# Probabilities times values as one float32 product per block, in place of three passes on high and low parts

**Profiler page.** One profiled execution on the slowest core, in us unless ns is written; L12 is line 12 of the kernel. 1 busy time (PEld: TensorE's weight loads), 2 busy tenths in 40 slices (PEclk: granted clock), 3 DMA queues, 4 the chain that ended last, 5 costly groups with the idle time before them and its releaser, 6 DMA issues.

```text
span 1527.7 us, 30089 instructions
## 1 busy us (share of the span) xinstructions
PE 1500.7 (98%) x10112; PEld 1378.8 (90%) x10112; DVE 1316.0 (86%) x2661; ACT 699.8 (46%) x1894; POOL 487.6 (32%) x331
## 2 busy tenths in 40 slices
PE   6998999999999999999999999999999999999998
PEld 5888899999999999999999999999999999998887
DVE  6767999999999999999999999999999988889564
ACT  5664444444444444444444444444444444445441
POOL 0112333333333333333333333333333333332000
PEclk9999999999999999999999999999999999999999
DMA  6111111110011111111001111111110000000011
GB/s 238 52 47 40 35 34 34 35 34 20 32 35 34 34 34 34 34 34 34 29 22 34 34 34 34 34 34 34 34 34 20 32 18 17 17 9 1 14 45 52
DMA packets 25765, 55.81 MB, mean 37 GB/s; under 512 B 2704, under 2 KB 3472, under 8 KB 25744
## 3 DMA queue, kind: packets, MB, share of 16 engines
q1 hardware_dynamic: 25744, 55.53, 11.0%
HBM read 51.33 MB, written 4.19 MB: 36 GB/s over the span
## 4 chain that ended last, share of the span: by engine, by line
PE 96%; DVE 2%; ACT 1%; DMA 0%; issue 0%; POOL 0%; ACTq 0%
PE ps L287 28%; PE ps L288 28%; PE ps L289 28%; PE ps L460 4%; PE ps L389 4%; PE ps L453 2%; PE ps L295 1%; PE ps L446 1%; PE ps L342 0%; DVE pT_lo L730 0%; DVE bn L692 0%; DVE qT_lo L730 0%; DMA x<-x_in 0%; DVE rope_s L889 0%; DVE x L812 0%; DVE scales L737 0%
## 5 line engine op out<-in xcount | busy, mean ns | idle before, releaser
L1019 POOL TENSOR_TENSOR rope_c<-rope_c,rope_s 128x512 f32<-128x512 f32 x128 | 164.5, 1285 | 478.3 <-DVE rope_s L889 478.3
L287 PE MATMUL ps<-xs_hi,w_hi 128*128 128x256 f32 x1024 | 290.3, 284 | 0.0
L288 PE MATMUL ps<-xs_hi,w_lo 128*128 128x256 f32 x1024 | 290.3, 284 | 0.0
L289 PE MATMUL ps<-xs_lo,w_hi 128*128 128x256 f32 x1024 | 290.3, 283 | 0.0
L646 ACT ACTIVATE probs<-ps,nmax 128x128 f32<-128x128 f32 (+1 forms) x512 | 208.5, 424 | 73.4 <-DVE nmax L916 73.2
L287 PE MATMUL ps<-w_hi,oT_hi 128*128 (+2 forms) x576 | 233.8, 406 | 0.9 <-DVE oT_lo L730 0.9
L288 PE MATMUL ps<-w_hi,oT_lo 128*128 (+2 forms) x576 | 226.0, 392 | 0.0
L289 PE MATMUL ps<-w_lo,oT_hi 128*128 (+2 forms) x576 | 225.6, 392 | 0.0
L529 ACT ACTIVATE xs_hi<-xT 128x1024 fp32r (+1 forms) x64 | 68.1, 1064 | 302.1 <-PE ps L289 302.1
L287 PEld LDWEIGHTS ps<-xs_hi,w_hi 128*128 128x128 f32 x1024 | 197.3, 193 | 0.0
L288 PEld LDWEIGHTS ps<-xs_hi,w_lo 128*128 128x128 f32 x1024 | 197.2, 193 | 0.0
(11 more groups left out here) (101 smaller groups left out, 3375.9 us busy)
## 6 DMA issues: line engine op xcount, KB each, us to landing
codes<-w_codes SPq DMA_DIRECT2D x64, 320.0 KB
scales<-w_scales SPq DMA_DIRECT2D x64, 320.0 KB
out<-x SPq DMA_DIRECT2D x8, 512.0 KB, 2.8
x<-x_in SPq DMA_DIRECT2D x1, 2560.0 KB, 13.6
xT<-f_weights SPq DMA_DIRECT2D x7, 320.0 KB, 6.3
codes<-f_weights SPq DMA_DIRECT2D x7, 320.0 KB
x<-x_in SPq DMA_DIRECT2D x3, 512.0 KB, 4.9
cosq<-cos_q SPq DMA_DIRECT2D x1, 128.0 KB, 13.0
```

The costliest lines, as they stand in the source:

```text
L287: pe.matmul(ps, a_hi, b_hi, start=first, stop=False, skip_group_check=True)
L288: pe.matmul(ps, a_lo, b_hi, start=False, stop=False, skip_group_check=True)
L289: return pe.matmul(ps, a_hi, b_lo, start=False, stop=last, skip_group_check=True)
L1019: pool.tensor_tensor(q, q, rope_s[:, 2 * b:2 * b + 2, :], ALU.add).then_inc(rope_done[b], 1)
```

**Old kernel.**

| what | value |
|---|---|
| median of three runs | 1529.59 us (1529.53 to 1530.19) |
| span of the profiled execution | 1527.7 us |
| TensorE (PE) busy | 1500.7 us, 98% of the span |
| VectorE (DVE) busy | 1316.0 us, 86% |
| ScalarE (ACT) busy | 699.8 us, 46% |
| GpSimd (POOL) busy | 487.6 us, 32% |
| share of TensorE in the chain that ended last | 96% |
| low parts of the probabilities on VectorE, 128x512 | 680 ns least, 681 ns median |
| a pass of probabilities and values on TensorE, 128x512 | 389 ns median, 192 of each of the three kinds |

**Computes.**

```
q = _rope(hidden @ dequant(q)); k = _rope(hidden @ dequant(k)); v = hidden @ dequant(v)
k, v = repeat(k, 4), repeat(v, 4)            # over the heads
scores = einsum('bhqd,bhkd->bhqk', q, k) * scale + causal_mask
attn   = softmax(scores)
out    = einsum('bhqk,bhkd->bhqd', attn, v)   # the product that is changed
return out @ dequant(o)
```

**Change tried.** The transposed probabilities and the values are copied from PSUM once, in float32, by the same ScalarE instructions that wrote the high parts. The low parts on VectorE are gone, and each block is one float32 matmul. The two buffers of tokens that the first feed-forward stage kept in the place of the probabilities are now buffers of their own. Waits on the low parts are now waits on the copies.

```diff
-        pT_hi = sb("pT_hi", [P, 3, 512], F32R)
-        pT_lo = sb("pT_lo", [P, 3, 512], F32R)
+        pT = sb("pT", [P, 3, 512])
+        fx0_hi = sb("fx0_hi", [P, 2 * D], F32R)
+        fx0_lo = sb("fx0_lo", [P, 2 * D], F32R)
...
-        v_hi = sb("v_hi", [P, HALVES, HD], F32R)
-        v_lo = sb("v_lo", [P, HALVES, HD], F32R)
+        v = sb("v", [P, HALVES, HD])
...
@@ TensorE, values(i, t)
                 for kc in range(t + 1):
                     k = (0 if t == 0 else 1 + kc)
-                    pe.wait_ge(ptl_done[k], n)
-                    mm = split_product(y_ps[t][:, :], (v_hi[:, kc, :], v_lo[:, kc, :]),
-                                       (pT_hi[:, k, :], pT_lo[:, k, :]), kc == 0, kc == t)
+                    pe.wait_ge(pt_copied[k], n)
+                    mm = pe.matmul(y_ps[t][:, :], v[:, kc, :], pT[:, k, :], start=kc == 0, stop=kc == t,
+                                   skip_group_check=True)
                 mm.then_inc(o_done[t], 1)
@@ ScalarE, item
-                split_hi(v_hi[:, :, :], kv_ps[:, :].rearrange("p (t k) -> p t k", t=HALVES)[:, :, P:S], vh_done)
+                split_hi(v[:, :, :], kv_ps[:, :].rearrange("p (t k) -> p t k", t=HALVES)[:, :, P:S], v_copied)
...
-                    split_hi(pT_hi[:, k, :], s_ps[:, k * 512:(k + 1) * 512], pth_done[k])
+                    split_hi(pT[:, k, :], s_ps[:, k * 512:(k + 1) * 512], pt_copied[k])
@@ VectorE, item
-                dve.wait_ge(vh_done, n)
-                split_lo(v_lo[:, :, :], kv_ps[:, :].rearrange("p (t k) -> p t k", t=HALVES)[:, :, P:S],
-                         v_hi[:, :, :], vl_done)
...
-                for k in range(3):
-                    dve.wait_ge(pth_done[k], n)
-                    split_lo(pT_lo[:, k, :], s_ps[:, k * 512:(k + 1) * 512], pT_hi[:, k, :], ptl_done[k])
```

More of the change, by code:

```diff
@@ L127, in build @@
         hg = rope_c[:, :, :].rearrange("p t n -> p (t n)")[:, 0:2 * ER]
-        fx_hi = [pT_hi[:, 0:2, :].rearrange("p t n -> p (t n)"), xs_hi[:, :, :].rearrange("p c t -> p (c t)")]
-        fx_lo = [pT_lo[:, 0:2, :].rearrange("p t n -> p (t n)"), xs_lo[:, :, :].rearrange("p c t -> p (c t)")]
+        fx_hi = [fx0_hi[:, :], xs_hi[:, :, :].rearrange("p c t -> p (c t)")]
+        fx_lo = [fx0_lo[:, :], xs_lo[:, :, :].rearrange("p c t -> p (c t)")]
         hT_hi, hT_lo = oT_hi[0:KC, 0, :], oT_lo[0:KC, 0, :]
@@ L177, in build @@
         mulk_done = sem("mulk_done")
-        vl_done = sem("vl_done")
-        ptl_done = [sem(f"ptl{k}_done") for k in range(3)]
+        v_copied = sem("v_copied")
+        pt_copied = [sem(f"pt{k}_copied") for k in range(3)]
         qtl_done, ktl_done = sem("qtl_done"), sem("ktl_done")
@@ L184, in build @@
         exp_done = [sem("exp0_done"), sem("exp1_done")]
-        vh_done, xsh_done = sem("vh_done"), sem("xsh_done")
-        pth_done = [sem(f"pth{k}_done") for k in range(3)]
+        xsh_done = sem("xsh_done")
         qth_done, kt_copied, kth_done = sem("qth_done"), sem("kt_copied"), sem("kth_done")
@@ L386, in scores @@
                     pe.wait_ge(kt_copied, n)
-                    need(pe, ptl_done[0], i)
+                    need(pe, pt_copied[0], i)
                     for h in range(REP):
@@ L394, in scores @@
                 pe.wait_ge(ktl_done, n)
-                need(pe, ptl_done[1], i)
-                need(pe, ptl_done[2], i)
+                need(pe, pt_copied[1], i)
+                need(pe, pt_copied[2], i)
                 for h in range(REP):
@@ L432, in project_kv @@
                 need(pe, ktl_done, j)
-                need(pe, vl_done, j)
+                need(pe, v_copied, j)
                 for t in range(HALVES):
@@ L465, in values @@
                 n = value(pe, i + 1)
-                pe.wait_ge(vl_done, n)
+                pe.wait_ge(v_copied, n)
                 need(pe, acc_done[t], i)
```

**Effect.** New time over old: 1.0215, so slower.

The kernel after the change takes 1562.37 us (median of four runs, 1561.36 to 1563.60) against 1529.56 us before, a ratio of 1.0215 with a 95% interval of 1.0201 to 1.0229: 32.8 us or 2.1% slower. The profiled execution went from 1527.7 to 1560.2 us.

The account below looks back on a forecast made before the run. The prediction took TensorE to bound the kernel where the change acts: 1529.6 us plus 36 us for 192 longer blocks, minus 2.5 us coming back, gives 1563 us, 8 times in 10 between 1557 and 1568 us.

Parts of the forecast that it names:

- TensorE bounds the long stretch, so the price of a block goes to the end: From 200 to 1390 us TensorE is busy for all 1190.00 us, so its change per block reaches the end almost whole.
- A float32 product of 512 columns costs about 0.87 us, a little less if part of it is fixed: Each of 192 blocks goes from 0.68 us to about 0.87 us (0.85 to 0.89), costing 0.17 to 0.21 us more.
- VectorE's low parts buy nothing in the long stretch: From 200 to 1390 us VectorE, busy for 1077.76 us, has slack, so dropping its low parts saves nothing there.
- At the first item the low parts lie in the chain, and 2 to 2.5 us come back: At the first item, dropping 1.89 us of low parts returns about 2, at most 2.5 us; longer blocks hide there.
- A fraction of a microsecond at the last item: At the last item, a fraction of a microsecond may come back from dropping VectorE's low parts.
- The other side: Float32 instructions of 512 columns cost about 0.23 us; 0.46 us blocks save 43 us. Faster by over 0.2%: chance 0.04.
- the 36 us of the sum: Likeliest added TensorE time of all 192 blocks, within 33 to 40 us.
- the credit at the ends: Time coming back at the first and last items, entered in the sum as 2.5 us.

**Why the prediction was right, and where it was off.**

The prediction was 1563 us, between 1557 and 1568, slower with a chance of 0.94. The kernel took 1562.37 us, 32.8 us or 2.15% more than before (interval 2.01 to 2.29%). Its terms:

- **TensorE bounds the long stretch, so the price of a block goes to the end.** Right. TensorE was busy for all of 1210 us from 200 to 1410 us after the change, as in the same stretch before. In a kernel before the change with only two of the three split passes, the whole took 1490.1 us in place of 1529.6 us, and an item fell by 0.66 us for three passes of 0.228 us.
- **A float32 product of 512 columns costs about 0.87 us, a little less if part of it is fixed.** Right in its mechanism, a little too high in its size. It is 0.86 us, 0.43 us for each of its two instructions. It was worked out from float32 products of 128 columns at 0.222 us by four times the columns, and a little of those 0.222 us doesn't grow: from 128 to 512 columns the price grew by 0.638 us, 1.66 ns per column, which leaves about 0.01 us per product, an estimate from these two prices. The added time per block was 0.178 us, inside the 0.17 to 0.21 us of the sum, and 64 items of 0.534 us make 34.2 us, not 36. The Trainium skill, page "FP8 and Floating Point Precision", section "TensorE Precision Notes", says that true float32 takes four passes through the array, high and low parts each with each. The trace agrees roughly: 0.86 us is 3.8 times the 0.228 us of a float32r pass, and the hand-made split had needed three.
- **VectorE's low parts buy nothing in the long stretch.** Right. With the low parts put back into the kernel after the change, unread, it took 1562.72 us, and the item 20.59 us, as without them. 136.5 us less work on VectorE moved the end by nothing that can be measured.
- **At the first item the low parts lie in the chain, and 2 to 2.5 us come back.** This step failed, in its path and in its overlap. The chain of waits at that item had run through the three low parts (1.89 us), and the longer blocks were to hide in the same wait. Instead the time from VectorE's first row in that chain to the scores of half 0 one item on grew by 1.11 us (26.18 to 27.29 us). Without the low parts the chain runs through GpSimd's rotation of the second pair of heads and then through TensorE's own scores and two of the item's three blocks, with no wait behind them in which they could hide. The low parts had also kept VectorE's dequantising away from that rotation. Without them it started beside it, the GpSimd addition took 1.90 in place of 1.27 us, the scores waiting for it started 0.64 us later, and in that trace it then worked at a lower granted clock (0.66 over 5 us), and its scores and blocks took another 1.42 us more. With the dequantising of that one item moved back, the addition took 1.27 us, the clock stayed at 1.00, and the kernel took 1559.84 us in its one run. Even then the scores of half 1 (by the start of their second pass) came only 1.11 us earlier than in the kernel before (7.24 for 8.35 us after that first VectorE row), and not 2 to 2.5 us. The 0.64 us are shown by that move; that the clock fell because of the longer wait is not, as the clock stayed at 1.00 after a wait of 2.54 us in the kernel with one float32r pass per block. The Trainium skill, page "SBUF — State Buffer", section "Who interferes with whom", says that a VectorE instruction with two SBUF inputs and a GpSimd instruction that reads SBUF exclude each other, the later one waiting for the earlier. The trace agrees: the dequantising (0.83 us) had begun 0.05 us before the addition, so the addition would wait 0.78 us by that rule, and it took 0.63 us more than in the kernel before.
- **A fraction of a microsecond at the last item.** Right in size. The part of the kernel behind the last of sixty steady items took 0.48 us less, although it holds eight of the longer blocks (1.4 us), so about 1.9 us came back. About 1.6 us of that is the clock, which nobody forecast: from the last transposes of the probabilities to the next block TensorE does the same work, and it took 5.28 us before (clock 0.68 over 5 us) and 3.69 us after (1.00). Why the clock fell in one execution and not in the other was not tried; with the low parts put back it was 0.76 there and the same work took 5.31 us. That leaves about 0.3 us for the last item.
- **The other side: a float32 product with a fixed part, 1485 us.** This didn't happen, since almost nothing of it is fixed. A block of 0.46 us, made with two split passes, gave 1490 us, so the sum for that case was off by 5 us.

The total was close partly by luck, for two errors that partly cancel: the blocks cost 1.8 us less than the 36 us of the sum, and the credit at the ends was 1.4 us (34.2 less 32.8) and not 2.5 us. In the two profiled executions 1.6 us of that credit is the clock near the end, and what was forecast to come back at the first item did not.

The main cause, then: on the engine that is never idle, three float32r passes of 0.228 us per block became one float32 product of 0.86 us, and 192 times 0.178 us is 34 us.

**What to carry to other kernels.**

Price a product by its passes on TensorE and not by the number of its instructions: here one plain float32 matmul took 3.8 float32r passes of the same size, so the split in three was the cheaper one, with TensorE as the bound and VectorE's low parts (136.5 us) in its slack. Ask of every engine that is relieved what it will start earlier and what that will meet: at the first item the expected gain met one dequantising that came 1.8 us earlier. And before a larger cut of TensorE's work, list the chains that hide behind it: with one pass per block in place of three the item should have fallen by 1.37 us and fell by 0.51 us, since a VectorE chain of 2.14 us had been covered by 2.94 us of TensorE work.

**What the runs showed of the hardware.**

The same instructions change their length with their neighbour. VectorE's low part of the queries (128x512, both inputs in SBUF) took 0.68 us alone and 2.12 us where GpSimd's low part of the tokens had started first; VectorE's dequantising of 128x640 took 0.81 us alone and 2.54 us in the same way; GpSimd's addition of 128x512 in the rotation took 1.27 us, and 1.90 us behind that dequantising; and GpSimd's low part of the tokens went from 2.42 to 2.99 us in most items once VectorE's dequantising stood ahead of it. None of it counts in the long stretch of the changed kernel, where TensorE never waits, and at the first item it did.

TensorE's granted clock after a wait didn't follow from the length of the wait alone. In the 5 us from 155 to 160 us, at the first item, it was 0.66 in the kernel after the change and 0.55 in the one with two split passes, and 1.00 in the kernel before it and in the four other kernels; the waits just ahead were 1.92 and 1.57 us long in the first two, and 2.54 us in the kernel with one float32r pass. Near the end of the kernel it was 0.68 over 5 us before and 1.00 after. A pass of 512 columns at the lower level took nearly twice its time (0.43 for 0.23 us). Each of the two falls that were measured was worth about 1.5 us (1.42 and 1.59 us), within the 2.2 us by which the executions of one kernel differ (1561.36 to 1563.60 us).
